# A fused adaLN block (linear attention, then a routed FFN): the router reads per-chunk sums, and the work around chunk 1 and one load change places

### What is the reference?

```python
# x [2, 2048, 256]; 16 heads of 16; 8 experts, D_FF 1024
mod = (silu(c) @ wmod).reshape(2, 6, 1, -1)
sa, ca, ga, sb, cb, gb = (mod[:, i] for i in range(6))
ga, gb = (sign(g) * maximum(abs(g), 0.25) for g in (ga, gb))
h = layernorm(x) * (1 + ca) + sa
q, k, v = split(h @ W_qkv)                 # per head
q, k = rope(q), rope(k)
qf, kf = elu(q * 16 ** -0.5) + 1, elu(k) + 1
kv, ks = einsum('bhtd,bhtv->bhdv', kf, v), kf.sum(t)
attn = einsum('bhtd,bhdv->bhtv', qf, kv) / maximum(qf . ks, 1e-6)
x = x + ga * (attn @ W_out)
h = layernorm(x) * (1 + cb) + sb
# router: one expert for each batch entry
scores = h.mean(tokens) @ Wr + br
e = argmax(scores)
x = x + gb * (relu(h @ W1[e] + b1[e]) @ W2[e] + b2[e])
```

### Which lines change?

The router no longer has VectorE reduce the four per-chunk sums and divide them: TensorE multiplies each chunk's sum by the router's weights and accumulates eight small products in PSUM where there were two, and the division by T joins the addition of the bias. `route_index` of batch 0 moves from chunk 3 to chunk 2 of batch 1 in VectorE's list, to where `route_mean` was. ScalarE waits for the router of the entry before it writes new sums. Around chunk 1 of batch 0, GpSimd's `norm` of chunk 3 goes behind the key rope, ScalarE's normalisation of chunk 3 behind the key exponential, `q_exp` of chunk 1 right behind it, and the transposition of chunk 3 behind the query product of chunk 2. In batch 1 ScalarE normalises chunk 3 of the second norm in chunk 1 and no longer in chunk 2. The load of x chunk 2 is issued ahead of the second modulation weights and the first query rope table.

```diff
@@ -85,8 +85,6 @@
         wr_sb = sb("wr_sb", [P, KD, E])
         br_sb = sb("br_sb", [1, E])
         hsum = sb("hsum", [P, KD, NC])
-        hsr = sb("hsr", [P, KD])
-        hmean = sb("hmean", [P, KD])
         score = sb("score", [1, E])
         top8 = sb("top8", [1, 8])
         topi = sb("topi", [1, 8], U32)
@@ -200,7 +198,6 @@
         s_warm = sem("warm_tile_zeroed")
         s_wog = sem("wout_gated")
         s_hsr = sem("route_chain")
-        s_hm = sem("hmean_ready")
         s_rt = sem("route_scores_in_psum")
         s_idx = sem("expert_index_ready")
         s_q = sem("q_in_psum")
@@ -338,9 +335,9 @@
             load(wmod_sb[:, :, 2 * D:3 * D], rows(wmod)[:, :, 2 * D:3 * D], CGATE)
             sp.dma_start(xres[:, 0, tiles(1), :], xv[0, :, tiles(1), :]).then_inc(s_x[1], 16)
             load(rk[:], ropek, CRK)
+            sp.dma_start(xres[:, 0, tiles(2), :], xv[0, :, tiles(2), :]).then_inc(s_x[2], 16)
             load(wmod_sb[:, :, 3 * D:], rows(wmod)[:, :, 3 * D:], CMODB)
             load(rq[:, 0, :, :], ropeq[:, 0, :, :], CRQ0)
-            sp.dma_start(xres[:, 0, tiles(2), :], xv[0, :, tiles(2), :]).then_inc(s_x[2], 16)
             load(wout_sb[:], rows(wout), CWO)
             load(rq[:, 1, :, :], ropeq[:, 1, :, :], CRQ1)
             sp.dma_start(xres[:, 0, tiles(3), :], xv[0, :, tiles(3), :]).then_inc(s_x[3], 16)
@@ -486,9 +483,9 @@
                             norm(1, b - 1, 3)
                         if c + 1 < NC:
                             h_low(b, c + 1)
+                        k_rope(b, c)
                         if (b, c) == (0, 1):
                             norm(0, b, 3)
-                        k_rope(b, c)
                     if (b, c) == (B - 1, NC - 1):
                         for f in range(LEAD - 1):
                             w1_low(0, f)
@@ -580,6 +577,8 @@
                             last = act_e.activation(h[:, k, :], turn_ps(n, b, c)[:, k, :], ACT.Identity,
                                                     bias=modcol[:, b, SA, k:k + 1], scale=modcol[:, b, CA, k:k + 1])
                 else:
+                    if b >= 1 and c == 0:
+                        act_e.wait_ge(s_rt, b)
                     for k in range(KD):
                         last = act_e.activation(h2T[:, b, k, toks(c)], turn_ps(n, b, c)[:, k, :], ACT.Identity,
                                                 bias=modcol[:, b, SB, k:k + 1], scale=modcol[:, b, CB, k:k + 1],
@@ -671,19 +670,19 @@
                         normalise_first(b, 2)
                     if b >= 1 and c == 1:
                         normalise(b - 1, 2)
-                    if b >= 1 and c == 2:
-                        normalise(b - 1, 3)
-                    if c >= 1:
+                    if c >= 1 and (b, c) != (0, 2):
                         q_exp(b, c - 1)
                     if b >= 1 and c == 1:
+                        normalise(b - 1, 3)
                         modulate(1, b - 1, 2)
-                    if (b, c) == (0, 1):
-                        normalise_first(b, 3)
                     if b >= 1 and c == 2:
                         modulate(1, b - 1, 3)
                     if (b, c) == (B - 1, NC - 1):
                         h2_high()
                     k_exp(b, c)
+                    if (b, c) == (0, 1):
+                        normalise_first(b, 3)
+                        q_exp(b, c)
                 if b == B - 1:
                     for f in range(LEAD - 1):
                         w1_high(0, f)
@@ -829,21 +828,15 @@
                                              tk[:, r, :, :].rearrange("p t a n -> p t (a n)"),
                                              ALU.min, ALU.add).then_inc(s_kf, 1)
 
-            def route_mean(b):
-
-                dve.wait_ge(s_hT[1], b * NC + NC)
-                dve.tensor_reduce(hsr[:], hsum[:], AX.X, ALU.add).then_inc(s_hsr, 1)
-                dve.wait_ge(s_hsr, 3 * b + 1)
-                dve.tensor_scalar(hmean[:], hsr[:], 1.0 / T, None, ALU.mult).then_inc(s_hm, 1)
-
             def route_index(b):
 
                 dve.wait_ge(s_rt, b + 1)
                 dve.wait_ge(s_const[CWR], 32)
-                dve.tensor_tensor(score[:], route_ps(b)[0:1, 0, 0:E], br_sb[:], ALU.add).then_inc(s_hsr, 1)
-                dve.wait_ge(s_hsr, 3 * b + 2)
+                dve.scalar_tensor_tensor(score[:], route_ps(b)[0:1, 0, 0:E], 1.0 / T, br_sb[:], ALU.mult,
+                                         ALU.add).then_inc(s_hsr, 1)
+                dve.wait_ge(s_hsr, 2 * b + 1)
                 dve.max(top8[:], score[:]).then_inc(s_hsr, 1)
-                dve.wait_ge(s_hsr, 3 * b + 3)
+                dve.wait_ge(s_hsr, 2 * b + 2)
                 if b >= 1:
                     dve.wait_ge(s_wl[0], 16 * b)
                 dve.max_index(topi[:], top8[:], score[:]).then_inc(s_idx, 1)
@@ -968,8 +961,6 @@
             for b in range(B):
 
                 for c in range(NC):
-                    if c == NC - 1 and b >= 1:
-                        route_index(b - 1)
                     if (b, c) not in EARLY:
                         k_products(b, c)
                     if (b, c) == (0, 0):
@@ -991,7 +982,7 @@
                     if b >= 1 and c == 0:
                         norm_stats(1, b - 1, NC - 1)
                     if c == 2 and b >= 1:
-                        route_mean(b - 1)
+                        route_index(b - 1)
                     if c == 2 and b + 1 < B:
                         norm_stats(0, b + 1, 0)
                     if c < NC - 1:
@@ -1063,8 +1054,6 @@
                         residual(B - 1, t + 2)
                 if t == 4:
                     gated_b2(0)
-                if t == TURN2[NC - 1] + 1:
-                    route_mean(B - 1)
                 if t == TURN2[NC - 1] + 3:
                     route_index(B - 1)
                 if b == 1 and g == 6:
@@ -1146,13 +1135,14 @@
                 mm.then_inc(s_grows, 1)
 
             def route_scores(b):
-                pe.wait_ge(s_hm, b + 1)
+                pe.wait_ge(s_hT[1], b * NC + NC)
                 if b + 1 < B:
                     pe.wait_ge(s_hT[0], (b + 2) * NC)
                 pe.wait_ge(s_const[CWR], 32)
                 for k in range(KD):
-                    mm = pe.matmul(route_ps(b)[0:1, 0, 0:E], hmean[:, k:k + 1], wr_sb[:, k, :],
-                                   start=(k == 0), stop=(k == KD - 1))
+                    for c in range(NC):
+                        mm = pe.matmul(route_ps(b)[0:1, 0, 0:E], hsum[:, k, c:c + 1], wr_sb[:, k, :],
+                                       start=(k == 0 and c == 0), stop=(k == KD - 1 and c == NC - 1))
                 mm.then_inc(s_rt, 1)
 
             def k_product(b, c):
@@ -1337,13 +1327,15 @@
                         mod_columns(1)
                     if (b, c) not in EARLY:
                         k_product(b, c)
-                        if c + 1 < NC:
+                        if c + 1 < NC and (b, c) != (0, 2):
                             turn(0, b, c + 1)
                         if (b, c) == (0, 0):
                             gate_rows(1)
                     if c == NC - 1 and b >= 1:
                         route_scores(b - 1)
                     q_product(b, c)
+                    if (b, c) == (0, 2):
+                        turn(0, b, c + 1)
                     if b >= 1 and c == 0:
                         turn(1, b - 1, 1)
                     if c == 1:
```

### Where does the old version spend its time?

One profiled execution on the slowest core, in us unless ns is written; L12 is line 12 of the kernel. 1 busy time (PEld: TensorE's weight loads), 2 busy tenths in 40 slices (PEclk: granted clock), 3 DMA queues, 4 the chain that ended last, 5 costly groups with the idle time before them and its releaser, 6 DMA issues.

```text
span 346.6 us, 5211 instructions
## 1 busy us (share of the span) xinstructions
PE 335.9 (97%) x1938; PEld 282.1 (81%) x1938; DVE 252.4 (73%) x422; ACT 157.4 (45%) x274; POOL 172.1 (50%) x181
## 2 busy tenths in 40 slices
PE   8999899999999979999999999999999999999996
PEld 4767677789788958788999898888888888888895
DVE  4599897698686776778896744738998587494752
ACT  1565845465898855235496422233443222222220
POOL 2449686289885973478994103007993220020200
PEclk9999999999999989999999999999999999999999
DMA  7992000000000024000000063100101001010011
GB/s 264 381 358 72 0 2 0 1 3 2 1 0 2 0 90 169 0 3 0 2 0 3 0 203 117 62 0 0 61 2 61 3 0 61 2 61 0 2 61 61
DMA packets 14890, 18.27 MB, mean 53 GB/s; under 512 B 1554, under 2 KB 12946, under 8 KB 14866
## 3 DMA queue, kind: packets, MB, share of 16 engines
q1 hardware_dynamic: 14066, 16.90, 14.6%
q10 hardware_dynamic: 800, 1.05, 0.9%
HBM read 13.76 MB, written 4.19 MB: 52 GB/s over the span
## 4 chain that ended last, share of the span: by engine, by line
PE 74%; POOL 8%; ACT 6%; DVE 5%; DMA 3%; issue 2%; SPq 1%; ACTq 0%; DVEq 0%; POOLq 0%
PE psT L1089 26%; PE psK L1089 7%; PE psG L1213 6%; PE psQ L1089 5%; PE psG L1305 4%; PE psK L1305 3%; PE psQ L1305 3%; DMA xres<-x 3%; PE psG L1307 2%; POOL qs L434 2%; PE psG L1265 2%; PE psQ L1265 2%; PE psK L1307 2%; PE psQ L1307 2%; PE psK L1243 2%
## 5 line engine op out<-in xcount | busy, mean ns | idle before, releaser
L659 ACT ACTIVATE act<-psT,b1c 128x512 f32<-128x512 f32 x64 | 43.8, 687 | 99.5 <-PE psT L1089 85.5
L467 POOL TENSOR_TENSOR xres<-xres,gb_b 128x1024 f32<-128x1024 f32 x8 | 20.3, 2534 | 100.4 <-PE psK L1307 39.5
L920 DVE CAST a_late<-act 128x512 fp32r<-128x512 f32 x32 | 25.4, 793 | 23.7 <-ACT act L659 23.7
L1089 PE MATMUL psT<-h2hi_even,w1split 128*128 128x512 f32 x128 | 35.9, 401 | 0.0
L1089 PE MATMUL psT<-h2hi_odd,w1split 128*128 128x512 f32 x128 | 35.2, 396 | 0.0
L1213 PE MATMUL psG<-xhat,kf 128*128 128x259 f32 x128 | 29.2, 382 | 1.3 <-DVE kf L828 0.9
L920 DVE CAST a<-act 128x512 fp32r<-128x512 f32 x32 | 17.6, 550 | 17.5 <-ACT act L659 17.3
L1213 PEld LDWEIGHTS psG<-xhat,kf 128*128 128x128 f32 x128 | 24.0, 189 | 6.7 <-issue 1.7
L922 DVE TENSOR_TENSOR a_late<-act,a_late 128x512 fp32r<-128x512 f32 x32 | 25.9, 810 | 1.1
L922 DVE TENSOR_TENSOR a<-act,a 128x512 fp32r<-128x512 f32 x32 | 24.8, 775 | 1.1
L1089 PEld LDWEIGHTS psT<-h2hi_even,w1split 128*128 128x128 f32 x128 | 22.0, 188 | 4.3 <-issue 0.4
(11 more groups left out here) (194 smaller groups left out, 852.0 us busy)
## 6 DMA issues: line engine op xcount, KB each, us to landing
rawcat<-w SPq DMA_DIRECT2D x4, 1024.0 KB, 7.3
xres<-x SPq DMA_DIRECT2D x7, 512.0 KB, 9.2
out<-xres SPq DMA_DIRECT2D x7, 512.0 KB, 2.9
rq<-ropeq SPq DMA_DIRECT2D x4, 512.0 KB, 9.9
rawcat<-wmod SPq DMA_DIRECT2D x1, 768.0 KB, 8.1
xres<-x ACTq DMA_DIRECT2D x1, 512.0 KB, 3.8
rawcat<-wmod SPq DMA_DIRECT2D x1, 512.0 KB, 5.4
h2T<-wqk ACTq DMA_DIRECT2D x1, 512.0 KB, 6.5
```

The source lines that it names most:

```text
L467: pool.tensor_tensor(v, v, gb_b2[:].unsqueeze(1).to_broadcast([P, TPC, D]), ALU.add).then_inc(s_xb, 1)
L659: act_e.activation(act[t % 2][:], psT[:, t % 2, :], ACT.Relu, bias=b1c[:, b, f:f + 1]).then_inc(s_act, 1)
L920: dve.tensor_copy(ahi[t % RING], act[t % 2][:]).then_inc(s_ahi, 1)
L1089: mm = pe.matmul(ps, lhs[k][a], rhs[k][r], start=first and j == 0, stop=last and j == len(passes) - 1, skip_group_check=shared)
```

### How fast was the old version?

| | |
|---|---|
| time, median of 3 | 347.72 us |
| time of the profiled execution | 348.37 us |
| span of its core | 346.6 us |
| mean granted TensorE clock | 0.994 |
| TensorE busy | 335.9 us (97%) |
| VectorE busy | 252.4 us (73%) |
| GpSimd busy | 172.1 us (50%) |
| ScalarE busy | 157.4 us (45%) |

### What did the forecast say?

TensorE, busy 335.9 of 346.6 us, was taken to set the pace, so only idle gaps and low clock could yield gains. 1.6 + 3.7 us gave a 5.3 us ceiling; less 0.6, 347.7 - 4.7 = 343.0 us, range 341.8 to 345.4.

### Did it help?

The kernel now needs 0.53% less time.

| | before | after |
|---|---|---|
| time, median | 348.08 us (4 runs, 347.64 to 348.50) | 346.16 us (4 runs, 346.05 to 346.39) |
| ratio | | 0.9947, 95% interval 0.9933 to 0.9962 |
| profiled execution, and its span | 348.37 us, 346.6 us | 346.27 us, 344.4 us |
| TensorE busy, granted clock | 335.9 us, 0.994 | 334.8 us, 1.0 |

The kernel is faster by 1.9 us, or 0.5%. 4.7 us were predicted, and 346.16 us lies above the range of 341.8 to 345.4.

What follows compares the result with a forecast made beforehand.

Steps and rivals of the forecast that it cites:

- a ceiling of 5.3 us: Whole kernel: the most the change could gain, 1.6 us around batch 0's chunks plus 3.7 us at its router.
- the query product should follow the key product with no gap: Router of batch 0: sums straight from ScalarE and the earlier normalisation remove TensorE's 2.1 us wait for hmean.
- four as the forecast has it: Each router: four more tiny matmuls on TensorE, said to cost some tenths of a us.
- 1.6 us of work return: Behind the router gap of batch 0: clock at 0.50 and 0.70 costs 1.0 + 0.6 us, returned if the gap goes.
- Sum here: 2.1 + 1.6 = 3.7 us: Router of batch 0: gain from the 2.1 us wait for hmean plus 1.6 us of work at the low clock.
- 0.6 us taken off in all: Deduction from the ceiling for the routers' tiny matmuls and for key features and expert weights not coming forward fully.
- The forecast way to a slower kernel: VectorE gets router scores late ahead of chunk 2's key feature; TensorE waits, clock falls, about 349.5 us; chance of slower 0.02.
- 0.9 us for the key feature and 0.7 us for xhat, 1.6 us in all: Batch 0, chunks 1 to 3: TensorE's waits for chunk 1's kf and for xhat before chunk 3's transposition go.

### Why was the prediction wrong, and where it was right?

The kernel became faster by 1.9 us (348.08 to 346.16 us) where 4.7 us were forecast. The direction was right, and so was the larger source, the router; the size was not.

**The main cause.** In the profiled execution of before, the router's wait for hmean (the mean of h, which VectorE made) and the low clock behind it held TensorE up for 3.3 us, and they did go. But the key features of chunk 3 of batch 1, made by VectorE, GpSimd and ScalarE in turn, start only 2.36 us sooner (128.43 us where it was 130.79 us), while TensorE came 4.05 us sooner to the accumulation of chunk 2 just ahead of them. So TensorE ran into them: it now waits 1.13 us there, and by the starts of its work 1.50 us of the gain are lost between 124.3 and 132.6 us.

The change to the router alone, with batch 0 left as it was, shows the same wait, of 1.11 us, and takes 347.10 us. With the exponential and relu of the keys of chunks 2 and 3 done on 8 of every 128 elements only, the wait falls to 0.38 us, and with VectorE's next query feature moved behind the copy of the key sums too, the kernel takes 345.28 us, 0.9 us less than after the change. That is 0.8 us of the give-back by the trace; the rest was not taken apart further.

The whole sum by the starts of TensorE's work: the forecast had a ceiling of 5.3 us, and the profiled spans differ by 2.2 us. Of the missing 3.1 us, 1.5 us went back at the key features, 0.8 us never came in batch 0, 0.4 us are short in the router and its clock, and 0.35 us were lost behind the first hidden product, about 0.3 us of them in the second router.

**The router: "the query product should follow the key product with no gap".** Right. TensorE reads the sums that ScalarE writes, the eight small products follow at once, and the query product of chunk 3 starts at 121.28 us where it was 123.97 us. Beyond the 0.77 us that it was early already, that is 1.92 us: by the starts of TensorE's work the wait is worth 2.2 us, less 0.3 us for the additional products. These are six more in each router (eight where there were two), and not four as the forecast has it.

**The clock: 1.6 us of work return.** Nearly right for TensorE's work in the profiled execution, and too high for the time. Before, behind a gap of 2.1 us, the granted clock was 0.50, the level of 1.2 GHz, and then 0.70 in two stretches of 2 us. After, it is 1.00, the level of 2.4 GHz, in both, and from the query product's start to that of the next key accumulation it takes 3.00 us where it took 4.36 us: 1.36 us. With the changes around batch 0 alone, where the gap stayed, the clock was 0.57 in both stretches. The new gap of 1.13 us was followed by no fall. But of 25 executions of the kernel before, 15 had a mean granted clock of 0.998 or more, so no fall as long as that, and their median is 348.10 us against 348.50 us for the 10 at 0.994 or 0.995. With the changes around batch 0 alone the difference is 0.6 us (three executions against seven). No trace was kept of the executions without the fall; the times suggest that this fall, ahead of the key features, costs the kernel some 0.4 to 0.6 us where it comes, and not 1.4 us. That fits the main cause, since without it TensorE would come to the same key features sooner, but no run shows it. The Trainium skill, "TensorE: Matmul & The Clock Gate", section "What's actually happening", says that the clock has these two levels and is set by how busy the array has been of late. The trace agrees: the low level shows only behind the gap of 2.1 us, in which TensorE did nothing, and not behind that of 1.13 us.

**The step that failed: "Sum here: 2.1 + 1.6 = 3.7 us", with 0.6 us taken off in all for the small products and for features and weights that lag.** The sum was of TensorE's own losses. The deduction was not worked out for the chain of key features, and it was the term that was too small: the features gave back 1.50 us and the small products took 0.3 us in each of the two routers. The rows that told it were in the trace of before (start us, us, what, and the idle time before it; the last row is the second half of the one accumulation, where TensorE comes to chunk 3):

```profile
127.34 0.74 POOL L441 TENSOR_TENSOR tk<-tk,uk 128x256 f32<-128x256 f32 x1
...
128.33 7.17 PE L1213 MATMUL psG<-xhat,kf 128*128 128x259 f32 x32
128.59 1.06 ACT L606 ACTIVATE h2hi_even<-h2T 128x1024 fp32r<-128x1024 f32 x1 [0.55 <-PE psQ L1089]
129.55 0.61 ACT L616 ACTIVATE uk<-tk 128x512 f32<-128x512 f32 x1
...
130.79 0.69 DVE L828 SCALAR_TENSOR_TENSOR kf<-uk,tk 128x512 f32<-128x512 f32 x1 [3.02 <-ACT tk L617]
...
131.83 3.67 PE L1213 MATMUL psG<-xhat,kf 128*128 128x259 f32 x16
```

From the feature's start at 130.79 us to its use at 131.83 us are 1.04 us. After the change, where TensorE waits for it, they are 0.74 us (128.43 to 129.17 us). So there were 0.30 us of slack against a gain of 4 us, and TensorE could come through here sooner by the feature's own 2.36 us and that slack, 2.66 us (131.83 to 129.17 us), and no more.

The 2.36 us have two sources. GpSimd's rope sum for the first part of chunk 3 ended 0.93 us sooner (128.08 us before, 127.15 us after): the feature of chunk 2 ahead of it, rid of VectorE's two operations for the mean, started only 1.05 us sooner (122.60 us against 123.65 us), as ScalarE delivered its input then. The other 1.44 us are ScalarE's: before, the key exponential of chunk 3 stood behind the high part of h2, which waited for TensorE's query product until 128.59 us.

**The moved normalisation.** I took it to be what lets the query product start. Put back (ScalarE normalises chunk 3 of the second norm in chunk 2 again), the query product waits 0.3 us only, but the kernel takes 347.05 us, 0.9 us more. Its worth lies in ScalarE's list: with it the query exponential of chunk 2 runs 2.2 us sooner, and the last key exponential, which stands behind it, 1.0 us sooner. The mechanism was missed. Without this move the new router products bring next to nothing: 347.05 us, a ratio of 0.9975 to the kernel before, where the changes around batch 0 alone have 0.9979, although the wait for hmean and the low clock behind it are gone from its trace. TensorE then waits 1.84 us for the key feature of chunk 3.

**The forecast way to a slower kernel: VectorE waits for the router's scores ahead of the key feature of chunk 2.** It did not come. VectorE took the scores at 121.39 us and was done with the index at 122.00 us, and then it still waited 0.60 us for ScalarE before that feature.

**Batch 0: 0.9 us for the key feature and 0.7 us for xhat, 1.6 us in all.** Less than half of it came: 0.67 us at the shift through wv (45.09 to 44.28 us), beyond the 0.14 us by which TensorE was early at the first key accumulation. The key accumulation of chunk 1 starts 1.31 us sooner and waits no longer. But the wait for xhat of chunk 3 stayed at 0.60 us, since its norm on GpSimd now comes behind the rope and the normalisation ends at 39.1 us, past the query product that was to cover it. And the modulation behind it waits for the query exponential that was put ahead of it, which costs 0.54 us at 44.28 us. With the changes around batch 0 and the load alone the kernel takes 347.47 us, 0.8 us less than before. That last 0.54 us is no mistake of the order: with the exponential of the queries of chunk 1 put back behind that modulation the wait went, but the key features of chunks 2 and 3 came later, and the kernel took 346.59 us, which was no gain.

**VectorE and GpSimd side by side.** The rope sum on GpSimd took 1.29 us at 119.16 us, while VectorE read its first input from PSUM, and 2.21 us at 116.99 us, while VectorE wrote a query feature out of two inputs in SBUF; VectorE's key feature took 1.22 us at its best in the kernel after and 1.6 to 2.0 us at its worst, then with a GpSimd operation already running. The Trainium skill, "SBUF — State Buffer", section "Who interferes with whom", says that a VectorE instruction with two inputs in SBUF contends with a GpSimd instruction that reads SBUF. The trace agrees. Both operations are on the chain of key features, so this may be part of why it doesn't follow TensorE; no run here took it away.

**What stays open.** The earlier load of x chunk 2 was never run by itself. VectorE's idle time before the statistics of that chunk fell from 3.56 to 0.36 us, and its first rope product started at 15.55 us where it was 17.20 us, but TensorE's key accumulation of chunk 0 moved by 0.14 us only, which is less than the 0.5 us by which it differs between the profiled kernels that share the load's order (28.99 to 29.51 us).

### What carries over to other kernels?

When a wait of the busiest engine is removed, look at once for the next thing that it needs from the other engines, and take the time between its delivery and its use in the old trace: a gain beyond that slack, and beyond what the change frees on that chain itself, comes back as a new wait. Sum a chain over all engines up to the point where they meet again, not over the waits of one engine. In lists that run in order, an operation can be worth moving for the sake of another that stands three places behind it, so a new small wait is not by itself a reason to move it back. And look at the granted clock of many executions before a low clock in one profile is priced: what it costs one engine is not what it costs the kernel.

### What was not expected?

In the profiled execution of before, the gap of 2.1 us was followed by a low clock that cost TensorE 1.4 us, and the new gap of 1.13 us cost nothing of the kind; yet 15 of 25 executions of the same kernel had no such fall and were only 0.4 us faster in the median. And taking 2.1 us of wait away from TensorE moved the chain of work that ended last off it: before, the chain ran through TensorE from 102.87 to 111.23 us and again from 123.79 us on, and after the change only from 129.17 us on, although TensorE is busy for 97% of the span in both kernels: 74% of the chain was TensorE's before, 71% after.
